# Causal heads: products of probabilities with values issued four steps at a time, ten places for probabilities

## Chip, cores and metric

The kernel runs on one core of one Trainium2 chip. The metric is device time in microseconds (us) of one execution; lower is better. The median of three runs before the change is 5221.52 us (5220.62 to 5223.0).

## The reference

The program is a chain of eight layers on 4096 rows of 128 numbers, each a residual update `x = x + layer(layernorm(x))`: graph layers that multiply with a 4096 x 4096 adjacency matrix, and expert layers between them. The change is in the fourth one, `_L1_ffn_ref`, an attention with a causal mask. With 4 heads of width 32, 4 query sets ("experts") per head and s = 4096:

```python
sx = einsum('bsh,ndh->bnsd', x, hl_w) + hl_b
q  = einsum('bnsd,neod->bneso', sx, wq); k, v = ... sx, wk / wv
scores = einsum('bnesd,bntd->bnest', q, k) * d ** 0.5 + causal
att = softmax(scores, axis=-1)
qkv = einsum('bnest,bntd->bnesd', att, v)
# then: gate softmax over the 4 query sets, mix, residual, layernorm,
# a small two-layer network with layernorm, a gate over the heads
```

So there are 16 causal attentions of 4096 x 4096 with keys and values of width 32, and some small per-row work after each.

## The kernel before, in words

Rows are in 32 tiles of 128; four tiles make a group of 512, and there are 8 groups (`G`). `heads_stage` (from L1669) is one block in which five engines walk through one list of events that the class `Schedule` writes; each engine executes its own part of each event, in the order of the list, and waits on semaphores for the others. The list is fixed when the program is built.

A *unit* is one head, one group of 512 query rows (`sg`) and one query set: 128 units. Two neighbouring units make a *pair* `w` (64 pairs), four units (two pairs) make one of 32 `STEPS` ("st"). The events are:

- `M` (L1727): one block of scores, 128 queries x up to 512 keys, fp16, for the row maximum. TensorE writes it to one of three banks of PSUM, 4, 5 and 6 (`RING`), and VectorE takes the maximum (L2075). TensorE may overwrite a bank when the maximum three before has been read (`m_read`). There are 2304 of these. Blocks on the diagonal are 128, 256, 384 or 512 wide and get the mask in a second matmul (L1737).
- After the last block of a unit VectorE reduces the partial maxima (L2079), GpSimd splits the negated maximum into three fp16 parts (L1944 to L1950), and `T` (L1740) turns them with TensorE; ScalarE copies them into rows 96 to 98 of the query operand (L1866). `T` comes 14 blocks (`TURN_LAG`) after the unit's last `M`.
- `E` (L1748): one *step* of a pair: one tile of 128 keys against 512 queries, once for each of the two units, fp16, into the three banks 0, 1 and 2 (`SCORE_BANKS`). ScalarE takes the exponential into `PT` (L1876), which has `SLOTS` places, one for each step; TensorE may write a score bank when the exponential three before is done. There are 1152 steps, with two exponentials each.
- `A` (L1766): the step's two products with the values, fp32. Unit 0 writes the lower and unit 1 the upper 64 partitions of the one bank `OUT`. Each is two entries in the profile. ScalarE must be done with the step's exponentials (`exped`); a place of `PT` is free again when `pv_done` says that its products are done.
- After the last `A` of a pair ScalarE copies `OUT` (L1883), and `O` (L1780) turns the result with four transposes; VectorE then divides (L2088 to L2094).
- After every second pair come `G` (L1788: four transposes of the attention output; ScalarE copies them, L1887), `H` (L1797: products with the gate weights, which read that copy; VectorE L2102 to L2107), and `Z`, six pieces of GpSimd work.
- `X`, five `Q` and `V` (L1706 to L1726) project the next group's queries, keys and values, one piece a step. ScalarE makes two copies of each `Q` (L1858, L1861), GpSimd subtracts (L1938).
- In the last head also `P`, `R`, `K`, `S`, `Y`, `U`, `W`, `F`, the small network and the gate. `R` reads what ScalarE copied of `P`, `W` what it copied of `U`.

`T`, `O`, `G`, `H`, `X`, `Q`, `V`, `P`, `R`, `S`, `U` and `W` share a single bank of PSUM, 3 (`SIDE`): each waits on TensorE until the one before has been read.

`Schedule.__init__` (L1564) writes the list. For each step it appends `E`, one block `M` (`maxima(goal - 1)`), at most one projection piece, perhaps a close, and one more `M` (`maxima(goal)`); the maxima run up to 84 blocks (`FULL_LEAD`) ahead of the exponentials. A close (`_close`, L1655) takes finished steps from the list `waiting`, appends their `A`, then entries of the queues `late` (`G`, `H`, `Z` with `None` as spacers) and `mixing` (the last head's network), and the `O` that is owed from a pair whose last `A` was in the close before. A close happens when more than `DELAY + 1` = 5 steps wait, and takes two: so after every second step there are two `A`, and the event list repeats `M E M M E M` between them. VectorE walks the same list, except that an `M` which follows `O`, `V`, `S` or `W` is put ahead of it (`dve_events`).

The maxima, the exponentials, the products and all TensorE work of the stage are in order within their engine: an instruction of TensorE that waits holds up everything behind it.

Of the kernel before, what the change touches and what calls it, by code (L numbers as in the profile page):

```python
# [34 lines left out]
class Core:  # L35


    def __init__(self, nc, ctx):
        self.nc, self.ctx, self.n, self.sems = nc, ctx, 0, []
        self.x = self.keep("x_nat", [P, T, D])  # L40
        self.xn = self.keep("x_normed", [P, T, D])
        self.xT = self.keep("x_normedT", [P, N])
        self.ident = self.keep("ident", [P, P])
        self.ident16 = self.keep("ident16", [P, P], FP16)
        self.deg = self.keep("deg", [P, T])
        self.banks = ctx.enter_context(nc.psum_tensor("banks", [P, 8, GW], FP32))
        self.psum = [self.banks[:, i, :] for i in range(8)]
# [1417 lines left out]
EPS_HEAD = 1e-8  # L1465
MASKED, MASK_UNIT = -60000.0, 64.0
VW = 2 * HD
SLOTS = 8
FIRST_LEAD, FULL_LEAD = 22, 84
TURN_LAG = 14  # L1470
DELAY = 4
# [8 lines left out]
class HeadTiles:  # L1480


    def __init__(self, core, own):
        nc = core.nc

        def sb(name, shape, dt=FP32):
            return own.enter_context(nc.sbuf_tensor("l1f_" + name, shape, dt))
# [18 lines left out]
        self.sx, self.kept = sb("sx", [P, XBUFS, GT, HD]), sb("kept", [P, XBUFS, GT, HD])  # L1506
        self.PT = sb("PT", [P, SLOTS, 2, GW])
        self.oT = sb("oT", [2 * VW, 2, GW])
# [52 lines left out]
class Schedule:  # L1561


    def __init__(self):  # L1564
        self.units = [(n, sg, e) for n in range(HEADS) for sg in range(G) for e in range(QS)]
        blocks = [("M", u, r, c) for u, (n, sg, e) in enumerate(self.units) for r in range(GT) for c in range(sg + 1)]
        ends = {}
        for i, x in enumerate(blocks):
            ends[x[1]] = i + 1
        ev, waiting, k, m, turned, projected = [], [], 0, 0, 0, 0  # L1570
        self.late, self.mixing, self.owed = [], [], None

        def projection(st):
            return [("X", st)] + [("Q", st, e) for e in range(QS + 1)] + [("V", st)]

        def maxima(upto):

            nonlocal m, turned
            while m < min(upto, len(blocks)) and blocks[m][1] // QS < projected:
                ev.append(blocks[m])  # L1580
                m += 1
                if turned < len(self.units) and m >= min(ends[turned] + TURN_LAG, len(blocks)):
                    ev.append(("T", turned))
                    turned += 1

        for st in range(2):
            ev.extend(projection(st))
        projected = 2
        coming = []
        maxima(FIRST_LEAD)  # L1590
        for w in range(len(self.units) // 2):
            n, sg, e = self.units[2 * w]
            if e == 0 and w // 2 + 2 < STEPS:
                coming += [projection(w // 2 + 2)[0], None, None, None] + projection(w // 2 + 2)[1:]
            for j in range(GT * (sg + 1)):
                if j == 0:
                    maxima(ends[2 * w + 1])
                    while turned <= 2 * w + 1:
                        ev.append(("T", turned))
                        turned += 1  # L1600
                ev.append(("E", w, j, k))
                waiting.append(("A", w, j, k))
                k += 1
                goal = 2 * k + min(FULL_LEAD, FIRST_LEAD + k)
                maxima(goal - 1)
                if coming:
                    piece = coming.pop(0)
                    if piece is not None:
                        ev.append(piece)
                        projected += piece[0] == "V"  # L1610
                if len(waiting) > DELAY + 1:
                    self._close(ev, waiting.pop(0), waiting.pop(0))
                maxima(goal)
        while waiting:
            self._close(ev, waiting.pop(0), waiting.pop(0))
        if self.owed is not None:
            self._turn_back(ev)
        while self.late or self.mixing:
            self._pop(ev, self.late or self.mixing)
        self.events = ev  # L1620

        self.maxima = [x for x in ev if x[0] == "M"]
        self.side = [x for x in ev if x[0] in "TOGHXQVPRSUW"]
        self.users = [x for x in ev if x[0] in "MTOGHXQVPRSUW"]
        self.turn = {x: i for xs in (self.maxima, self.side) for i, x in enumerate(xs)}
        self.rank = {}
        seen = dict.fromkeys("MTOGHXQVPRSUW", 0)
        for x in self.users:
            seen[x[0]] += 1
            self.rank[x] = seen[x[0]]  # L1630

        self.dve_events = list(ev)
        for i in range(len(ev) - 1):
            if ev[i][0] in "OVSW" and ev[i + 1][0] == "M":
                self.dve_events[i:i + 2] = [ev[i + 1], ev[i]]
# [16 lines left out]
            self.late += [None, ("G", st), None, ("H", st)] + [("Z", st, i) for i in range(Z_PIECES)]  # L1652
        self.owed = None

    def _close(self, ev, a, b):  # L1655

        ev += [a, b]
        _, w, j, _k = b
        for _ in range(1 + (len(self.late) > 5)):
            self._pop(ev, self.late)  # L1660
        for _ in range(2):
            self._pop(ev, self.mixing)
        if self.owed is not None:
            self._turn_back(ev)
        if j == GT * (self.units[2 * w][1] + 1) - 1:
            self.owed = w


def heads_stage(core, h):  # L1669
# [19 lines left out]
    with nc.Block() as block:  # L1689
        @block.tensor  # L1690
        def _(pe):
# [13 lines left out]
            for x in sch.events:  # L1705
# [60 lines left out]
                elif x[0] == "A":  # L1766
# [8 lines left out]
                    for ee in range(2):  # L1775
                        last = nc.tensor.matmul(core.psum[OUT][ee * VW:(ee + 1) * VW, lo:GW], h.V[:, n % 2, j, :],  # L1776
                                                h.PT[:, k % SLOTS, ee, lo:GW], start=(j == 0),
                                                stop=(j == GT * sg + GT - 1), skip_group_check=True)
# [65 lines left out]
        def _(act):  # L1844
            for x in sch.events:
# [22 lines left out]
                elif x[0] == "E":  # L1868
                    _, w, j, k = x
                    if k >= SLOTS:  # L1870
                        act.wait_ge(s["pv_done"], k + 1 - SLOTS)
                    lo = max(0, j - GT * sch.units[2 * w][1]) * P
                    for ee in range(2):
                        b = 2 * k + ee
                        act.wait_ge(s["s_full"], b + 1)
                        nc.scalar.activation(h.PT[:, k % SLOTS, ee, lo:GW], core.psum[b % SCORE_BANKS][:, lo:GW], ACT.Exp,  # L1876
                                             scale=ROOT).then_inc(s["exped"], 1)
# [422 lines left out]
```

## Time and profile before

| | |
|---|---|
| median of three runs | 5221.52 us |
| the profiled execution's own time | 5223.22 us |
| its span, first to last instruction | 5221.4 us |
| busy in the span: TensorE, VectorE, ScalarE, GpSimd | 87%, 65%, 56%, 22% |
| mean granted TensorE clock | 0.933 |
| maxima L2075 | 1366.1 us in 2304 |
| exponentials L1876 | 1134.4 us in 2304 |
| products with values L1776 | 1067.2 us in 4608 entries |
| scores for maxima L1734 | 808.4 us in 2304 |
| scores for exponentials L1760 | 697.5 us in 2304 |

The heads stage reaches from about 1195 to 3810 us of the span. The profile's time of one matmul includes its way through the array, so matmuls that follow each other overlap in the records: how far two starts lie apart tells what TensorE is held for. "PE" is the matmuls, "PEld" the loading of weights, "DVE" VectorE, "ACT" ScalarE, "POOL" GpSimd. In a timeline the number after the start is the time to the end of the last of the merged instructions, and the bracket is the idle time of that engine before it with what ended it.

### The profile page before, as it was taken

How to read it: one execution, taken by the hardware profiler on the slowest of the kernel's cores; microseconds unless marked ns; L12 is line 12 of the kernel's file. 1: busy time of each engine (PE TensorE's matmuls, PEld its weight loads, DVE VectorE, ACT ScalarE, POOL GpSimd, SP SyncE). 2: the span in 40 equal slices, each digit the busy share in tenths (PEclk: the TensorE clock that was granted, in tenths of full speed). 3: DMA queues.
4: the chain of work that ended last, by engine and by line, in shares of the span. 5: the costliest groups of instructions: out<-in, count | busy, mean ns of one | idle time of the engine just before them, and what ended most of it. 6: DMA issues, size and time to landing. Idle time of an engine off the chain costs nothing. (4 is left out here: it accounts for less than half of the span.)

```text
span 5221.4 us, 81951 instructions
## 1 busy us (share of the span) xinstructions
PE 4516.9 (87%) x29008; PEld 2592.7 (50%) x29008; DVE 3402.7 (65%) x5380; ACT 2908.5 (56%) x4561; POOL 1138.0 (22%) x1938
## 2 busy tenths in 40 slices
PE   7778879958999989999899998999949887785998
PEld 3666668843333333333333333333338884574665
DVE  8875579946666456664566635566459986887554
ACT  6644467735555646556465664555536654564555
POOL 6100000023221233112331123443100000002555
PEclk9988999978999979999799997999969998897999
DMA  2750134400000000000000000000024420392000
GB/s 89 259 211 0 65 113 161 168 12 1 1 1 1 1 1 1 1 1 1 1 1 1 1 1 1 1 1 1 1 97 161 162 95 13 132 335 81 0 0 16
DMA packets 33685, 285.75 MB, mean 55 GB/s; under 512 B 5989, under 2 KB 14069, under 8 KB 16810
## 3 DMA queue, kind: packets, MB, share of 16 engines
q1 hardware_dynamic: 33450, 282.82, 14.8%
q8 instruction: 123, 2.02, 0.2%
q14 instruction: 112, 0.92, 0.1%
HBM read 280.71 MB, written 2.10 MB: 54 GB/s over the span
## 5 line engine op out<-in xcount | busy, mean ns | idle before, releaser
L2075 DVE TENSOR_REDUCE l1f_pm<-banks 128x1 f32<-128x512 f32 (+3 forms) x2304 | 1366.1, 641 | 708.1 <-PE banks L1734 423.7
L1876 ACT ACTIVATE l1f_PT<-banks 128x512 f32<-128x512 f32 (+3 forms) x2304 | 1134.4, 563 | 883.8 <-PE banks L1760 676.5
L1776 PE MATMUL banks<-l1f_PT,l1f_V 128*64 128x512 f32 (+3 forms) x4608 | 1067.2, 585 | 0.0
L1734 PE MATMUL banks<-l1f_kT,l1f_qT 96*128 96x512 f16 (+3 forms) x2304 | 808.4, 387 | 32.7 <-DVE l1f_pm L2075 31.0
L1760 PE MATMUL banks<-l1f_qT,l1f_kT 99*128 99x512 f16 (+3 forms) x2304 | 697.5, 369 | 22.9 <-ACT l1f_PT L1876 19.8
L1776 PEld LDWEIGHTS banks<-l1f_PT,l1f_V 128*64 128x64 f32 x4608 | 287.0, 139 | 504.4 <-issue 255.2
L1734 PEld LDWEIGHTS banks<-l1f_kT,l1f_qT 96*128 96x128 f16 x2304 | 228.3, 101 | 510.3 <-DVE l1f_pm L2075 297.8
L1760 PEld LDWEIGHTS banks<-l1f_qT,l1f_kT 99*128 99x128 f16 x2304 | 216.5, 99 | 309.3 <-ACT l1f_PT L1876 180.6
L1342 PE MATMUL banks<-l2g_R,l2a_PT 128*128 128x129 f32 x2048 | 258.0, 279 | 31.8 <-ACT l2a_PT L1273 27.9
L1342 PEld LDWEIGHTS banks<-l2g_R,l2a_PT 128*128 128x128 f32 x2048 | 241.2, 193 | 45.2 <-ACT l2a_PT L1273 38.8
L1342 PE MATMUL banks<-l1g_R,l1a_PT 128*128 128x129 f32 x2048 | 252.4, 276 | 11.2 <-PE banks L1327 9.0
L607 POOL TENSOR_TENSOR l3e_halves<-l3e_hid,l3e_halves 128x512 f16<-128x512 f32 (+1 forms) x192 | 221.7, 1156 | 177.9 <-ACT l3e_halves L556 160.2
L1342 PEld LDWEIGHTS banks<-l1g_R,l1a_PT 128*128 128x128 f32 x2048 | 238.0, 191 | 20.5 <-issue 16.2
L1944 POOL TENSOR_TENSOR l1f_m<-l1f_nm,l1f_zero 128x4 f16<-128x4 f32 x128 | 27.6, 215 | 944.3 <-DVEq L2080 941.7
L620 DVE SCALAR_TENSOR_TENSOR l3e_hid<-banks,l3e_sil 128x512 f32<-128x512 f32 (+1 forms) x192 | 132.6, 691 | 122.7 <-ACT l3e_sil L595 122.7
L872 PE MATMUL banks<-l0a_Rs,l0a_high 128*128 128x258 f16 x1024 | 177.7, 275 | 38.9 <-DVE l0a_low L896 38.9
L595 ACT ACTIVATE l3e_sil<-banks 128x512 f32<-128x512 f32 (+1 forms) x192 | 114.4, 596 | 168.0 <-PE banks L286 168.0
L872 PE MATMUL banks<-l3a_Rs,l3a_high 128*128 128x256 f16 x1024 | 175.9, 275 | 36.5 <-DVE l3a_low L896 36.5
L1938 POOL TENSOR_TENSOR l1f_qT<-l1f_rest,l1f_qT 32x512 f16<-32x512 f32 x128 | 147.3, 1151 | 246.4 <-ACT l1f_rest L1861 242.5
L224 PE MATMUL banks<-ident,x_normed 128*128 128x128 f32 x256 | 49.0, 380 | 168.3 <-DVE x_normed L193 168.3
L1273 ACT ACTIVATE l2a_PT<-banks 128x1024 f32<-128x1024 f32 x128 | 128.6, 1020 | 108.9 <-PE banks L1327 101.8
L286 PE MATMUL banks<-l3f_xs,l3f_w1s 128*128 (+1 forms) x576 | 156.6, 381 | 34.9 <-ACTq L589 34.9
(449 smaller groups left out, 7944.6 us busy)
## 6 DMA issues: line engine op xcount, KB each, us to landing
l0a_tiles<-adjT_dram SPq DMA_DIRECT2D x32, 2048.0 KB, 8.1
l1a_tiles<-adj_dram SPq DMA_DIRECT2D x32, 2048.0 KB, 8.1
l2a_tiles<-adj_dram SPq DMA_DIRECT2D x32, 2048.0 KB, 8.0
l3a_tiles<-adjT_dram SPq DMA_DIRECT2D x32, 2048.0 KB, 8.8
l3f_w<-L_ffn_w_dram SPq DMA_DIRECT2D x2, 1364.0 KB
out_dram<-x_nat SPq DMA_DIRECT2D x1, 2048.0 KB, 8.7
l2f_w<-L_ffn_expert_w_dram SPq DMA_DIRECT2D x3, 384.0 KB, 5.1
l0f_w<-L_ffn_W_dram SPq DMA_DIRECT2D x1, 1024.0 KB, 5.6
```

Source lines behind the costliest of these rows:

```text
L286: last = nc.tensor.matmul(out, a[:, ka, a_cols], b[:, kb, b_cols], start=(i == 0), stop=(i == 2))
L607: nc.gpsimd.tensor_tensor(halves[0:m, b, c, 1, :], hid[0:m, b, c, :], halves[0:m, b, c, 0, :], ALU.subtract).then_inc(split, 1)
L620: nc.vector.scalar_tensor_tensor(hid[0:m, s % 2, c, :], core.psum[C + c][0:m, :], 1.0 / WEIGHT_UNIT, sil[0:m, c, :], ALU.mult, ALU.mult).t ...
L872: last = nc.tensor.matmul(core.psum[q % 2][:, 0:2 * width], high[:, q % S, block_j], Rs[:, j, :, :].rearrange("p k w -> p (k w)"), start=( ...
L1273: nc.scalar.activation(PT[:, 2 * b:2 * b + 2, :], core.banks[:, 2 * (b % 2):2 * (b % 2) + 2, :], ACT.Exp if leaky else ACT.Copy).then_inc( ...
L1342: last = nc.tensor.matmul(core.psum[4 + q % OB][:, 0:D + 1], PT[:, j // GT, j % GT * P:(j % GT + 1) * P], R[:, j, :], start=(j == 0), stop ...
L1734: last = nc.tensor.matmul(bank[:, 0:width], h.qT[0:STACK, u // QS % QBUFS, e, r * P:(r + 1) * P], h.kT[0:STACK, n % 2, c * GW:c * GW + wid ...
L1760: last = nc.tensor.matmul(bank[:, lo:GW], h.kT[:, n % 2, j * P:(j + 1) * P], h.qT[:, w // 2 % QBUFS, e + ee, lo:GW], start=True, stop=not ...
L1776: last = nc.tensor.matmul(core.psum[OUT][ee * VW:(ee + 1) * VW, lo:GW], h.V[:, n % 2, j, :], h.PT[:, k % SLOTS, ee, lo:GW], start=(j == 0) ...
L1876: nc.scalar.activation(h.PT[:, k % SLOTS, ee, lo:GW], core.psum[b % SCORE_BANKS][:, lo:GW], ACT.Exp, scale=ROOT).then_inc(s["exped"], 1)
L1938: nc.gpsimd.tensor_tensor(dst, h.rest[lo:lo + HD, sch.rank[x] % 2, :], dst, ALU.subtract)
L2075: nc.vector.tensor_reduce(h.pm[:, r, c:c + 1], ring_bank(x)[:, 0:width], AX.X, ALU.max).then_inc(s["m_read"], 1)
```

## The change

The close happens when more than `DELAY + 3` = 7 steps wait, and takes four steps; a close takes twice as many entries from `late` (2 or 4 instead of 1 or 2) and `mixing` (4 instead of 2). `PT` has ten places instead of eight. The two `while waiting` loops at the end take four as well. A pair has 4 x (sg + 1) steps, so four closed together always belong to one pair.

```diff
-SLOTS = 8
+SLOTS = 10
...
-                if len(waiting) > DELAY + 1:
-                    self._close(ev, waiting.pop(0), waiting.pop(0))
+                if len(waiting) > DELAY + 3:
+                    self._close(ev, waiting.pop(0), waiting.pop(0), waiting.pop(0), waiting.pop(0))
                 maxima(goal)
         while waiting:
-            self._close(ev, waiting.pop(0), waiting.pop(0))
+            self._close(ev, waiting.pop(0), waiting.pop(0), waiting.pop(0), waiting.pop(0))
...
-    def _close(self, ev, a, b):
-
-        ev += [a, b]
-        _, w, j, _k = b
-        for _ in range(1 + (len(self.late) > 5)):
+    def _close(self, ev, *four):
+
+        ev += four
+        _, w, j, _k = four[-1]
+        for _ in range(2 + 2 * (len(self.late) > 5)):
             self._pop(ev, self.late)
-        for _ in range(2):
+        for _ in range(4):
             self._pop(ev, self.mixing)
         if self.owed is not None:
             self._turn_back(ev)
```

The event list becomes: four `A`, then `G`/`H`/`Z` and others, perhaps `O`, then `M E M M E M M E M M E M` (with `T` and projection pieces in between), then the next four `A`. The instructions themselves, their number and their operands are the same, except for the size of `PT`.

## Rows read from the trace of the kernel before

**Rows 1.** The profile's table of engines: busy us (share) xinstructions.
```profile
PE 4516.9 (87%) x29008; PEld 2592.7 (50%) x29008; DVE 3402.7 (65%) x5380; ACT 2908.5 (56%) x4561; POOL 1138.0 (22%) x1938
```

**Rows 2.** Stretches: us, busy (x) of PE, PEld, DVE, ACT, POOL, clock, DMA, GB/s.
```profile
1195.00:3810.00 2615.00, 2435.11 (x11898) 918.47 (x11898) 1497.46 (x2845) 1466.77 (x2925) 729.43 (x1598) 0.95 0.00 1
1835.00:1951.00 116.00, 99.32 (x420) 40.41 (x419) 65.23 (x134) 49.18 (x96) 42.70 (x94) 0.75 0.00 1
1951.00:2480.00 529.00, 504.56 (x2552) 186.36 (x2550) 306.51 (x570) 320.23 (x640) 123.69 (x292) 1.00 0.00 1
```

**Rows 3.** Timeline of PE, one plain round: start, us, engine, line, operation.
```profile
2079.48 1.94 PE L1776 MATMUL banks<-l1f_PT,l1f_V 128*64 128x512 f32 x8
2081.35 0.39 PE L1734 MATMUL banks<-l1f_kT,l1f_qT 96*128 96x512 f16 x1
2081.58 0.60 PE L1760 MATMUL banks<-l1f_qT,l1f_kT 99*128 99x512 f16 x2
2082.01 0.60 PE L1734 MATMUL banks<-l1f_kT,l1f_qT 96*128 96x512 f16 x2
2082.45 0.65 PE L1760 MATMUL banks<-l1f_qT,l1f_kT 99*128 99x512 f16 x2
2082.93 0.38 PE L1734 MATMUL banks<-l1f_kT,l1f_qT 96*128 96x512 f16 x1
2083.24 1.94 PE L1776 MATMUL banks<-l1f_PT,l1f_V 128*64 128x512 f32 x8
```

**Rows 4.** The same round on DVE, ACT and PEld.
```profile
2081.78 2.54 DVE L2075 TENSOR_REDUCE l1f_pm<-banks 128x1 f32<-128x512 f32 x4 [1.50 <-PE banks L1734]
2082.05 2.06 ACT L1876 ACTIVATE l1f_PT<-banks 128x512 f32<-128x512 f32 x4 [1.70 <-PE banks L1760]
2082.70 0.10 PEld L1760 LDWEIGHTS banks<-l1f_qT,l1f_kT 99*128 99x128 f16 x1 [0.38 <-ACT l1f_PT L1876]
```

**Rows 5.** Timeline of PEld inside one group of products.
```profile
2310.48 0.14 PEld L1776 LDWEIGHTS banks<-l1f_PT,l1f_V 128*64 128x64 f32 x2 [0.28 <-ACT l1f_PT L1876]
2310.91 0.14 PEld L1776 LDWEIGHTS banks<-l1f_PT,l1f_V 128*64 128x64 f32 x2 [0.29 <-issue]
```

**Rows 6.** DVE and PEld of a round that has six maxima.
```profile
1267.23 2.22 DVE L2075 TENSOR_REDUCE l1f_pm<-banks 128x1 f32<-128x512 f32 x4 [0.36 <-PE banks L1734]
1267.97 0.10 PEld L1734 LDWEIGHTS banks<-l1f_kT,l1f_qT 96*128 96x128 f16 x1 [0.38 <-DVE l1f_pm L2075]
1268.57 0.10 PEld L1734 LDWEIGHTS banks<-l1f_kT,l1f_qT 96*128 96x128 f16 x1 [0.48 <-DVE l1f_pm L2075]
```

**Rows 7.** Timeline of DVE in a round with O.
```profile
2301.09 0.20 DVE L2088 RECIPROCAL l1f_rec<-banks 128x8 f32<-128x8 f32 x1
2302.22 1.88 DVE L2075 TENSOR_REDUCE l1f_pm<-banks 128x1 f32<-128x512 f32 x3
```

**Rows 8.** Timeline of PE, ACT and DVE around G and H.
```profile
2712.25 0.66 PE L1793 MATMUL banks<-ident,l1f_at 128*128 128x128 f32 x4
2712.74 0.38 PE L1734 MATMUL banks<-l1f_kT,l1f_qT 96*128 96x512 f16 x1
2712.94 0.60 ACT L1887 ACTIVATE l1f_atT<-banks 128x512 f32<-128x512 f32 x1 [0.77 <-PE banks L1793]
...
2715.65 1.10 PE L1722 MATMUL banks<-l1f_wvi,l1f_sx 32*128 32x64 f32 x8 [0.78 <-ACT l1f_rest L1861]
...
2719.47 0.38 PE L1734 MATMUL banks<-l1f_kT,l1f_qT 96*128 96x512 f16 x1
...
2720.24 0.68 DVE L2075 TENSOR_REDUCE l1f_pm<-banks 128x1 f32<-128x512 f32 x1
```

**Rows 9.** Groups of instructions by line and form.
```profile
L2075 DVE TENSOR_REDUCE l1f_pm<-banks 128x1 f32<-128x512 f32 x1920 | 1239.3, 686 | 586.4 <-PE banks L1734 423.7 <-PE banks L1737 144.7
L1866 ACT ACTIVATE l1f_qT<-banks 3x512 f16<-3x512 f32 x128 | 75.5, 590 | 131.6 <-PE banks L1745 129.5
L1861 ACT ACTIVATE l1f_rest<-banks 32x512 f32<-32x512 f32 x160 | 94.1, 588 | 5.1 <-POOLq L1939 3.2
```

## The prediction

> **What bounds the kernel now.** I read the table of engines first: TensorE is busy 87% of the span, no other engine over 65% [rows 1]. The chain that ended last only tells of the last expert layer, so the stage is read from stretches: the heads stage takes 2615 us, half of the span, with TensorE 2435 us busy, VectorE 1497 and ScalarE 1467 [rows 2]. In the long middle of a head TensorE is 505 of 529 us busy at the full clock, 2.4 GHz; between two heads, where maxima alone run, the clock is 0.75 on average [rows 2].
>
> Busy time overlaps, so I go to the timeline of one plain round, two steps [rows 3]. From the start of the products at 2079.48 to the next scores at 2081.35 are 1.87 us; from there to the next products at 2083.24 are 1.89 us. A round is 3.76 us, so two rounds (four steps) take 7.52 us. Score matmuls follow each other at 0.215 us (2081.58 to 2082.01 for two). A pass of the products, both units side by side, takes 0.43 us [rows 5], and two steps have four passes, 1.72 us of the 1.87. Between the last score matmul (2082.93) and the products are 0.31 us instead of 0.215. So a changeover into products and out again costs 0.15 + 0.10 = 0.25 us, and only 0.05 us of the round is a wait, the fourth E behind ScalarE [rows 4].
>
> VectorE starts a maximum 0.43 us after its matmul started (2081.35 to 2081.78), and one every (2.54 - 0.69)/3 = 0.62 us when it has work [rows 4, 9]. A round needs four, 2.5 of 3.76 us. ScalarE starts 0.47 us after its matmul, then one exponential every 0.49 us, (2.06 - 0.60)/3, four in 3.76 us. Neither is a bound on average. What they do need is the time in which TensorE multiplies with values: the score matmuls come faster than they are read, and only three banks for each lie between.
>
> **The change, part by part.** *Changeovers.* 1152 steps in groups of two are 576 changeovers, in groups of four 288. Removed: 288 x 0.25 = 72 us.
>
> *The longer run of scores.* Between two groups of products there are now eight M and eight E where there were four and four. TensorE could write the eighth M at 15 x 0.215 = 3.2 us of the section. But an M waits for the maximum three before it. When it has to, its weights load 0.74 us after that maximum started: in a round with six maxima the DVE row starts at 1267.23 and the waiting load at 1267.97, and the next waits again until 1268.57 [rows 6]. That is the present kernel showing what a longer run does. So the eighth M needs the fifth maximum, which starts at 0.43 + 4 x 0.62 = 2.91, and begins at 2.91 + 0.74 = 3.65. With the 0.31 to the products the section is 3.96 us. The products of four steps take 1.87 + 1.72 = 3.59. Together 7.55 us against 7.52: the changeover is paid back in waits. One maximum in six is on the diagonal and may be narrower (1920 of 2304 are not [rows 9]); where a narrow one is among the first four of a section, the wait is up to 0.3 us shorter. I take 0.1 us for a third of the 288 groups: **-10 us** for both parts. Bounds: if VectorE's spacing did not bind, -72 us and the 0.05 us waits of the fourth E, -86; if ScalarE's eight exponentials and VectorE's maxima delay each other in full, by another 0.15 us a group, +43.
>
> *O.* VectorE puts three instructions for O between the first and the second maximum: 2301.09 to 2302.22, 1.13 us [rows 7]. Before, the fourth M did not need the second maximum, and the products that followed hid it all. Now the fifth to eighth M do: second maximum at 1.05 + 1.13, fifth 1.86 later, the eighth M at 4.78 instead of 3.65. So +1.1 us for a pair. For half of the 64 pairs the section also holds Q and V, before which TensorE waits anyway for ScalarE (0.78 us before V [rows 8]) and VectorE catches up: 0.3 us there. 32 x 1.1 + 32 x 0.3 = **+45 us**. Bounds 15 and 70.
>
> *G and H.* `late` is None, G, None, H, six Z. Ten entries are more than five, so the first close now takes four: G and H at once, where a close and two steps lay between. H needs the copy of G's result. G starts at 2712.25, the next matmul could at 2712.74, but the copy starts at 2712.94, takes 0.60 and is seen at about 2713.59 [rows 8]: 0.85 us in which TensorE waits, right after the products, with both rings empty, so nothing covers it. 32 x 0.85 = **+27 us**. H's three VectorE instructions also delay the first maximum: 0.77 us after its matmul instead of 0.43 (2719.47 to 2720.24) [rows 8], and the chain of five carries it on: 32 x 0.34 = **+11 us**.
>
> *The last head's network.* Four entries at a time put P with R and U with W into one close, each with a ScalarE copy between, as G and H: 7 groups x 2 x 0.85 = **+12 us**. K runs on VectorE during the products: nothing.
>
> *T.* Its ScalarE copy, 0.59 us [rows 9], comes before later exponentials. Eight exponentials in a section: the eighth E needs the fifth, 0.47 + 4 x 0.49 + 0.65 after the first E (0.65 by 2082.05 to 2082.70 [rows 4]), 3.1 us, which lies under VectorE's bound; with T before it, 0.3 us over. In half of the cases this adds to what a T cost: **+5 us** for 128, bounds -5 and +25.
>
> *Q.* ScalarE makes two copies of 0.59 us for each of five Q [rows 9], and the next Q waits for the bank. A step with Q is then bound by ScalarE at about 2.15 us, and the four now in one section have a single group of products to hide behind: the first three steps' exponentials are hidden either way, about 0.4 us more for each of 31 projections: **+12 us**, bounds -15 and +60.
>
> *Scores without maxima.* About 40 rounds (the last 84 blocks' lead, and the end of each head) have E alone. Fourth E at 0.47 + 0.65 = 1.12 in a section of two steps, eighth at 3.08 in one of four; with 0.31 and the products: 2 x (1.43 + 1.87) = 6.60 before, 3.39 + 3.59 = 6.98 after, 20 x 0.38 = **+7 us**.
>
> *Ten places.* The exponentials of step k need the products of step k-10, issued one whole group before: no wait. Where E is issued, the step's own exponentials are four steps old or more when their products come: no wait there either. Nothing.
>
> **The sum**: -10 + 45 + 27 + 11 + 12 + 5 + 12 + 7 = +109 us. The profiled execution took 5223.22 us (span 5221.4, 1.8 us around it), 1.7 above the median of the runs shown. So 5332 on its scale, 5331 on the median's; I say **5330 us**.
>
> Weighed against a rule of the Trainium skill: "TensorEngine Tiling (Array Packing)", Key Properties, says that changing the tiling mode drains TensorE. The products use half-width column tiles, the scores do not, and the 0.10 us lost on the way in and 0.15 on the way out agree. By that rule alone the change saves 72 us; by the rows the waits take it back.
>
> **Rivals.** *The rings don't bind.* If VectorE and ScalarE keep up inside a longer section, the changeovers and small waits are won, -86, and G to H, H and the network still cost +50: 5223 - 36 = 5187. For: average load of both is under 70%. Against: the waits in [rows 6]. It decides below a spacing of about 0.5 us a maximum. Chance 0.14.
>
> *A draw.* The plain sections win 20 to 40 us more than I say, since many hold a narrow block, and O is mostly hidden by other waits: -45, +20, +50 - 25: about 5223. Chance 0.12.
>
> *Clustering behind ScalarE and GpSimd.* Four Z pieces at once hold GpSimd, so Q's subtractions and T's parts come late; and O, T, Q in one section add instead of overlapping. One late chain of 2 us for each of 31 projections adds 62: 5390. For: Q's copies already meet late GpSimd (3.2 us in [rows 9], so little). Chance 0.17.
>
> *The clock rises.* From rows: 0.95 over 2615 us is 0.05 x 2 x 2615 = 260 us at half speed, and twice as fast in them would save up to 130. Yet the loss lies between heads (0.75 there, 1.00 inside [rows 2]), where the change moves little. A quarter of it won gives 5300; with the waits smaller too, 5190. Chance 0.04. The Trainium skill, "Perfetto Trace Analysis", Matmul Optimizations, says that power follows use and that matmuls should run back to back in batches, which is this rival's rule; no batch here grows where the clock is low.
>
> **How the numbers follow.** My forecast has 0.53. Its own range, from the bounds of O, Q and the sections, is 5285 to 5380. The cases below it and the one above widen 8 in 10 to 5195 to 5395. About 0.2% (10 us) is what a measurement of this kernel can tell from no change. Faster: the rings' case, the clock's, and a little of the draw, 0.20. Same: most of the draw, 0.10. Slower: 0.70, with the forecast and the clustering.
>
> **What would show it.** In the changed kernel's timeline a plain group of products takes 3.6 us, with sections of 3.8 to 4.0 us, not 3.5; loads of L1734 behind L2075 wait in every section, at the seventh M above all; sections with O take 5.1 us and more besides the transposes; between G and H are 0.9 us of idle TensorE. The prediction is wrong if plain sections last 3.5 us, or if TensorE does not wait between G and H.

## The result, and the profile after

The changed kernel takes 5444.96 us, median of 4 runs (5441.3 to 5447.08), against 5221.28 us for the kernel before on the same chip: a ratio of 1.0427, 95% interval 1.0409 to 1.0445. The change costs 224 us. The forecast was 109 us and the sign was right; the measured time lies outside the range, which ended at 5395. Most of the 115 us beyond the forecast turns out to be TensorE's clock: a version that keeps the clock up is 87 us faster.

The page of the changed kernel, the lines that answer to [rows 1] and to the table before it:

```profile
span 5444.4 us, 81949 instructions
PE 4633.7 (85%) x29008; PEld 2644.7 (49%) x29008; DVE 3383.6 (62%) x5380; ACT 2901.4 (53%) x4561; POOL 1130.2 (21%) x1938
PEclk9989999969999979999799997888978998897999
L2075 DVE TENSOR_REDUCE l1f_pm<-banks 128x1 f32<-128x512 f32 (+3 forms) x2304 | 1351.2, 639 | 831.7 <-PE banks L1734 582.3
L1876 ACT ACTIVATE l1f_PT<-banks 128x512 f32<-128x512 f32 (+3 forms) x2304 | 1122.9, 569 | 914.0 <-PE banks L1760 670.9
L1776 PE MATMUL banks<-l1f_PT,l1f_V 128*64 128x512 f32 (+3 forms) x4608 | 1047.0, 599 | 0.0
```

No engine has more work than before: VectorE, ScalarE and GpSimd are 19, 7 and 8 us less busy. TensorE's number of instructions is the same, but its busy time rose by 117 us, although the products themselves (L1776) fell from 1067.2 to 1047.0. An engine with the same work and more busy time runs slower or overlaps less. The stage by stretches of the trace, as in [rows 2], shows which:

```profile
1195.00:4035.00 2840.00, 2553.01 (x11890) 974.12 (x11890) 1479.10 (x2846) 1459.60 (x2924) 722.04 (x1598) 0.90 0.00 1
2313.63:2351.00 37.37, 31.86 (x136) 12.28 (x134) 16.16 (x34) 20.43 (x38) 5.83 (x6) 0.82 0.00 1
```

The stage grew from 2615 to 2840 us, so the whole loss is in it, and its mean clock fell from 0.95 to 0.90. Summed over the clock's records between the first and last exponential, 550 us of the stage are granted at 1.2 GHz where 267 were. The second row is one stretch inside a head of the changed kernel, three groups of four steps with the queries' projection, O, V, G and H. It has a mean clock of 0.82. The same twelve steps of the same head in the kernel before took 31.52 us at 0.95:

```profile
2234.28:2265.80 31.52, 27.98 (x135) 11.04 (x133) 16.57 (x34) 20.03 (x39) 11.12 (x17) 0.95 0.00 1
```

A plain stretch went as computed. One section between products, and one group of products a little later, changed kernel, timelines of PE and of the engines it waits for:

```profile
2354.54 0.39 PE L1734 MATMUL banks<-l1f_kT,l1f_qT 96*128 96x512 f16 x1
2354.97 3.93 DVE L2075 TENSOR_REDUCE l1f_pm<-banks 128x1 f32<-128x512 f32 x7 [2.17 <-PE banks L1734]
2355.24 3.62 ACT L1876 ACTIVATE l1f_PT<-banks 128x512 f32<-128x512 f32 x7 [3.37 <-PE banks L1760]
2356.87 0.10 PEld L1760 LDWEIGHTS banks<-l1f_qT,l1f_kT 99*128 99x128 f16 x1 [0.33 <-ACT l1f_PT L1876]
2357.56 0.10 PEld L1734 LDWEIGHTS banks<-l1f_kT,l1f_qT 96*128 96x128 f16 x1 [0.50 <-DVE l1f_pm L2075]
2358.53 0.20 PEld L1776 LDWEIGHTS banks<-l1f_PT,l1f_V 128*64 128x64 f32 x4 [0.42 <-ACT l1f_PT L1876]
...
2374.23 3.65 PE L1776 MATMUL banks<-l1f_PT,l1f_V 128*64 128x512 f32 x16
2377.82 0.39 PE L1734 MATMUL banks<-l1f_kT,l1f_qT 96*128 96x512 f16 x1
```

Four steps' products take 3.59 us (2374.23 to 2377.82, computed 3.59), the section 3.99 us (2354.54 to 2358.53, computed 3.96). VectorE and ScalarE each work through it without a pause, seven instructions in one merged row (the eighth starts behind the end of the window), and TensorE waits now for one and now for the other. One of these seven maxima, the fifth, is only 128 wide, so 3.93 us is less than seven full ones take; the seventh M, which the last wait of VectorE's chain holds, needs the fourth. Against 7.52 us for two plain rounds of [rows 3] that is 7.58: the changeover saved is paid back in waits.

The stretch at a clock of 0.82 looks like this, PE alone:

```profile
2318.86 0.42 PE L1716 MATMUL banks<-l1f_sxs,l1f_wqs 96*96 96x512 f16 x1 [0.80 <-ACT l1f_rest L1861]
2321.05 0.42 PE L1716 MATMUL banks<-l1f_sxs,l1f_wqs 96*96 96x512 f16 x1 [0.91 <-ACT l1f_rest L1861]
2323.24 0.61 PE L1745 MATMUL banks<-ident,l1f_m 128*128 128x128 f16 x4 [1.61 <-ACT l1f_rest L1861]
...
2325.48 5.24 PE L1776 MATMUL banks<-l1f_PT,l1f_V 128*64 128x512 f32 x16
2330.65 0.65 PE L1785 MATMUL banks<-ident,l1f_oT 128*128 128x128 f32 x4
...
2332.92 0.42 PE L1716 MATMUL banks<-l1f_sxs,l1f_wks 96*96 96x512 f16 x1 [0.74 <-DVE l1f_at L2091]
...
2334.62 1.15 PE L1722 MATMUL banks<-l1f_wvi,l1f_sx 32*128 32x64 f32 x8 [0.41 <-ACT l1f_rest L1861]
...
2339.22 5.20 PE L1776 MATMUL banks<-l1f_PT,l1f_V 128*64 128x512 f32 x16
2344.35 0.66 PE L1793 MATMUL banks<-ident,l1f_at 128*128 128x128 f32 x4
2345.78 1.03 PE L1802 MATMUL banks<-l1f_gw,l1f_atT 128*128 128x4 f32 x8 [0.78 <-ACT l1f_atT L1887]
```

The two groups of products take 5.17 and 5.13 us from their start to the next instruction, where the plain one took 3.59. The clock's records grant 1.2 GHz from 2321.9 to 2328.7 and from 2335.5 to 2342.4. The first fall comes after waits of 0.8 and 0.9 us ahead of Q and inside the third, the 1.6 us ahead of T, with no group of products between them. The second comes after 0.74 us, in which the last Q waits until VectorE has read what O wrote, and 0.41 us ahead of V. So a wait can be paid twice: once as itself, and again when the long group behind it runs at half speed. The kernel before has such a place too, smaller: in the same head, after waits of 0.80, 0.75 and 1.12 us with a group of products between the first two, its clock is at 1.2 GHz from 2244.2 to 2247.6 us. The last row is H behind G, with TensorE idle between them as forecast: of the 1.43 us between 2344.35 and 2345.78 G needs 0.49, and 0.94 are wait (0.85 forecast).

To see where 224 us are, I cut both traces at the same steps (start of the step's first exponential) and grouped the changed kernel's sections by what side work its event list has in them. Of 288 sections the last is left out, and the first eight steps, before the rhythm starts, are not compared.

```
side work in the section      sections  before us  after us  difference  at 1.2 GHz before, after
O, Q, V                           17      182.9     252.7      +69.8          3    92
G, H                              13       99.6     127.7      +28.1          0    48
O, T                              18      139.6     155.7      +16.1          0     0
T                                 35      269.0     282.8      +13.8          3     3
O, Q, no maxima                    3       85.0      97.5      +12.6         49    77
Q, T                              13      181.7     193.1      +11.4         20    68
none                              79      595.4     604.9       +9.6          7     2
O                                  5       39.2      48.3       +9.2          0     0
long bursts of maxima              6      157.4     148.9       -8.5        112    87
X                                 13       90.8      98.1       +7.3          0     0
all others                                                      about +56
```

The rows O Q V, G H, and O Q without maxima, all with much low time after the change, hold half of the loss. "All others" have some 100 us of the added low time too. Two things limit what a row says. The cut at an exponential lies behind the products and the side work that follow the section's last score. So TensorE's wait between G and H falls into the section before the one whose list has them: 17 of the 29 recorded waits of this kind lie in the row O, Q, V and none in G, H, whose +28.1 us come with 48 us at 1.2 GHz. And cut at the starts of the products instead, the 79 sections without side work come out 5.5 us shorter and not 9.6 longer.

### The profile page after: what moved, and what is told of

Its sections match the earlier page's. It is cut to its first block and busy times, and to the rows that moved or that the text cites. A ratio compares the mean times of both kernels' runs of the same rounds, so it can differ in the third digit from the quotient of the medians.

```text
span 5444.4 us, 81949 instructions
## 1 busy us (share of the span) xinstructions
PE 4633.7 (85%) x29008; PEld 2644.7 (49%) x29008; DVE 3383.6 (62%) x5380; ACT 2901.4 (53%) x4561; POOL 1130.2 (21%) x1938
## 5 line engine op out<-in xcount | busy, mean ns | idle before, releaser
L2075 DVE TENSOR_REDUCE l1f_pm<-banks 128x1 f32<-128x512 f32 (+3 forms) x2304 | 1351.2, 639 | 831.7 <-PE banks L1734 582.3
L1876 ACT ACTIVATE l1f_PT<-banks 128x512 f32<-128x512 f32 (+3 forms) x2304 | 1122.9, 569 | 914.0 <-PE banks L1760 670.9
L1776 PE MATMUL banks<-l1f_PT,l1f_V 128*64 128x512 f32 (+3 forms) x4608 | 1047.0, 599 | 0.0
L1734 PE MATMUL banks<-l1f_kT,l1f_qT 96*128 96x512 f16 (+3 forms) x2304 | 842.4, 405 | 62.6 <-DVE l1f_pm L2075 53.0
L1760 PE MATMUL banks<-l1f_qT,l1f_kT 99*128 99x512 f16 (+3 forms) x2304 | 753.1, 387 | 49.8 <-ACT l1f_PT L1876 39.0
L1776 PEld LDWEIGHTS banks<-l1f_PT,l1f_V 128*64 128x64 f32 x4608 | 324.4, 146 | 616.4 <-issue 434.3
L1760 PEld LDWEIGHTS banks<-l1f_qT,l1f_kT 99*128 99x128 f16 x2304 | 228.7, 102 | 358.0 <-ACT l1f_PT L1876 228.0
```

Of the source, the lines that this page charges most:

```text
L1734: last = nc.tensor.matmul(bank[:, 0:width], h.qT[0:STACK, u // QS % QBUFS, e, r * P:(r + 1) * P], h.kT[0:STACK, n % 2, c * GW:c * GW + wid ...
L1760: last = nc.tensor.matmul(bank[:, lo:GW], h.kT[:, n % 2, j * P:(j + 1) * P], h.qT[:, w // 2 % QBUFS, e + ee, lo:GW], start=True, stop=not ...
L2075: nc.vector.tensor_reduce(h.pm[:, r, c:c + 1], ring_bank(x)[:, 0:width], AX.X, ALU.max).then_inc(s["m_read"], 1)
```

## The experiments

Each kernel was run beside the kernel before on the same chip (5220.9 to 5222.7 us). In the expectations theory A is that waits alone make the loss, as the prediction added them up, and theory B that the clock makes the larger part of it. Code is cut at "...". "Time at 1.2 GHz" is the sum over the clock's records between the first and the last exponential.

**Products alone, side events alone.** The change has two halves. The first kernel groups four steps' products but keeps `late`, `mixing` and O after every second step:

```diff
                 if len(waiting) > DELAY + 3:
                     self._close(ev, waiting.pop(0), waiting.pop(0), waiting.pop(0), waiting.pop(0))
+                elif k % 2 == 0 and k > DELAY:
+                    self._close(ev)
```
(with `SLOTS = 10`, the old numbers of pops in `_close`, and an empty close behind each group of the last loop)

> The kernel before with four steps' products together and ten places, but the entries of late and mixing, and O, still after every second step as before. Theory A (waits as summed in the prediction: sections bound by the chain of maxima, O in front of it): plain sections as in the changed kernel, 7.55 us for four steps, O still costs about 1 us each, G and H apart again: 5221 - 10 + 45 + 24 = about 5280 us. Theory B (the larger part of the loss is the clock: TensorE's time at 1.2 GHz in the stage went from 264 to 551 us, set off where long waits meet): 5280 if the low time falls back to near 264 us here, about 5370 if the longer sections with Q and V set it off by themselves. Rival C (grouping the products is the gain, and the grouping of side events the whole loss): below 5221, about 5160.

Measured: 5408.14 us, ratio 1.0357 (1.0337 to 1.0378), +186 us; 557 us at 1.2 GHz. The second keeps two steps' products and moves the side events:

```diff
     def _close(self, ev, a, b):
...
         ev += [a, b]
         _, w, j, _k = b
-        for _ in range(1 + (len(self.late) > 5)):
-            self._pop(ev, self.late)
-        for _ in range(2):
-            self._pop(ev, self.mixing)
-        if self.owed is not None:
-            self._turn_back(ev)
+        if _k % 4 == 3:
+            for _ in range(2 + 2 * (len(self.late) > 5)):
+                self._pop(ev, self.late)
+            for _ in range(4):
+                self._pop(ev, self.mixing)
+            if self.owed is not None:
+                self._turn_back(ev)
```

> The kernel before with products after every second step and eight places, but late, mixing (in double number) and O only after every fourth step. Theory A: only G to H, H and the network's pairs: 5221 + 50 = about 5270 us, O hidden as before. Theory B: if two events in one place set off the low clock, about 5350 with over 450 us of the stage at 1.2 GHz; if not, 5270 with about 270. Rival C (side events are the whole loss): about 5440.

Measured: 5286.82 us, ratio 1.0121 (1.0102 to 1.0141), +64 us; 301 us at 1.2 GHz. So the side events cost a little more than was computed for them (50), and hardly touch the clock: 34 us more of low time are worth half of that, 17 us, at most. Grouping the products, which was computed at +59 with its share of O, T and Q, costs three times as much, more than either theory gave it, and brings the whole fall of the clock with it. Rival C of the first run falls: grouping products is no gain that something else eats. In that kernel the sections with Q lost most: those with Q and T went from 181.7 to 223.6 us with 109 us at 1.2 GHz instead of 20.

**G and H apart.**

```diff
-            self.late += [None, ("G", st), None, ("H", st)] + [("Z", st, i) for i in range(Z_PIECES)]
+            self.late += [None, ("G", st), None, None, None, ("H", st)] + [("Z", st, i) for i in range(Z_PIECES)]
```

> The changed kernel with two more spacers between G and H in late, so that they fall into two closes. Theory A: -27 us of waits, 5445 - 27 = about 5418. Theory B: the section with G and H took 11.7 to 12.1 us where 10.2 were computed, and the clock is low in it; if the wait between G and H, added to those around Q and V before it, sets the low clock off, the low periods go as well and it is 5340 to 5380; if Q and V do it alone, 5418.

Measured: 5415.48 us, ratio 1.0375 (1.0354 to 1.0395), 29 us less than the changed kernel, where "32 x 0.85 = 27 us" were expected. The wait itself is in the traces: TensorE idles 0.78 us ahead of H in 29 recorded places of the changed kernel, and in one of this one. But the time at 1.2 GHz fell as well, from 550 to 485 us, so a part of the 29 us may be the clock's. Most of the low time stays without that wait; it is not what sets it off, or only for a small part.

**Eight places.** `SLOTS = 8` in the changed kernel.

> The changed kernel with eight places for probabilities. Theory A: no exponential waits for a place either way, 5440 to 5450. Rival: ten places were needed, over 5470.

Measured: 5442.87 us (two runs, 5433.58 and 5452.16), ratio 1.0421 (1.0390 to 1.0451), within the interval of the changed kernel. The two runs lie 18 us apart, so this shows no effect of ten places down to some 10 us, and no more.

**The clock itself: idle work in the waits.** TensorE gets matmuls whose results are overwritten, just ahead of the instructions at which it waits:

```diff
...
+            def filler(i, n):
...
+                x = upcoming[i]                  # the next M in the list
+                bank = ring_wait(x)              # waits until that bank is free
+                for m in range(n):
+                    nc.tensor.matmul(bank[:, m % 4 * P:(m % 4 + 1) * P], core.ident16[:, :],
+                                     h.unit[:, :], start=True, stop=True)
...
+                if x[0] == "H":
+                    filler(i, 12)
+                elif x[0] in "QV":
+                    filler(i, 8)
```

> The changed kernel with idle work for TensorE where it waits: 12 matmuls of 128 x 128 (about 0.66 us) ahead of each H and 8 (0.44 us) ahead of each Q and V, written to the next M's bank, which M overwrites. It adds about 100 us of TensorE work in all, most of it inside waits. Theory B (the clock): the time at 1.2 GHz in the stage falls from 551 us to under 350, and the kernel gets faster although it does more, 5340 to 5400. Theory A (waits alone): the waits are as long as before and what does not fit in them is added, 5445 to 5480.

Measured: 5357.99 us, ratio 1.0263 (1.0243 to 1.0283). A kernel that does everything the changed one does and some 1800 matmuls more is 87 us faster. The time at 1.2 GHz fell from 550 to 246 us. The stage, and the same twelve steps as above, now with a clock of 1.00, by stretches:

```profile
1195.00:3946.00 2751.00, 2527.79 (x13691) 1046.73 (x13689) 1476.92 (x2843) 1459.97 (x2925) 722.37 (x1598) 0.96 0.00 1
2273.36:2305.50 32.14, 29.36 (x194) 14.41 (x192) 16.05 (x34) 20.21 (x38) 5.75 (x6) 1.00 0.00 1
```

The products in it, from the timeline of PE (L1797 is the products' line in this version):

```profile
2284.37 0.38 PE L1737 MATMUL banks<-l1f_sxs,l1f_wqs 96*96 96x512 f16 x1
2284.68 3.65 PE L1797 MATMUL banks<-l1f_PT,l1f_V 128*64 128x512 f32 x16
2288.27 0.66 PE L1806 MATMUL banks<-ident,l1f_oT 128*128 128x128 f32 x4
```

37.37 us became 32.14, and the products 5.17 us became 3.59. This separates the two theories: by waits alone, added work can't make the kernel faster. What is left of the distance to the kernel before is 137 us, filler included, and the forecast of the waits was 109. The advice of the Trainium skill in "Perfetto Trace Analysis", Matmul Optimizations, to issue matmuls back to back in batches agrees with the filler; making one kind of batch longer did the opposite here, since it gathered the waits between batches.

**Is VectorE's chain the bound of the long section?** Each maximum reads half of its columns, and the exponentials' scale is a tenth; number and order of instructions are unchanged.

```diff
-                    nc.vector.tensor_reduce(h.pm[:, r, c:c + 1], ring_bank(x)[:, 0:width],
+                    nc.vector.tensor_reduce(h.pm[:, r, c:c + 1], ring_bank(x)[:, 0:width // 2],
```

> The changed kernel with each maximum reading only the left half of its block (and a smaller scale in the exponentials against overflow; same number and size of instructions otherwise), so VectorE starts one every 0.35 instead of 0.62 us. Theory A (the chain of maxima bounds the long section): a plain four steps fall from 7.58 to about 7.15 us and O's extra 1.1 us mostly goes: 5445 - 100 to 150 = about 5320. Rival (the products or ScalarE bound the section): plain sections stay at 7.5 us, 5430 or more.

> The same halved maxima in the kernel before: there the products hide VectorE. Theory A: 5205 to 5220, so that the distance between the two kernels shrinks from 223 to about 110 us. Rival (maxima bound both alike): 5120 or less.

Measured: the changed kernel 5309.76 us, ratio 1.0170 (1.0150 to 1.0190), and the kernel before 5143.43 us, 0.9851 (0.9832 to 0.9870). The changed kernel's total (-135) would pass for theory A, but the kernel before (-78) lies between what A and its rival gave, and the time at 1.2 GHz fell in both, from 550 to 344 us and from 267 to 142, so the totals mix waits and clock. The sections are clearer: a plain four steps take 7.44 us, not the 7.15 expected. There ScalarE holds TensorE, in the version with halved maxima:

```profile
2292.58 0.43 DVE L2075 TENSOR_REDUCE l1f_pm<-banks 128x1 f32<-128x256 f32 x1 [3.48 <-PE banks L1734]
2292.85 3.54 ACT L1876 ACTIVATE l1f_PT<-banks 128x512 f32<-128x512 f32 x7 [3.32 <-PE banks L1760]
2294.48 0.10 PEld L1760 LDWEIGHTS banks<-l1f_qT,l1f_kT 99*128 99x128 f16 x1 [0.37 <-ACT l1f_PT L1876]
2295.46 0.10 PEld L1760 LDWEIGHTS banks<-l1f_qT,l1f_kT 99*128 99x128 f16 x1 [0.40 <-ACT l1f_PT L1876]
```

VectorE now pauses, ScalarE does not, and every wait is for an exponential. So the section has two chains almost equally long, 7.58 us by both and 7.44 by ScalarE's alone. About half of the gain of the kernel before is elsewhere: its longest pause of the exponentials between two heads, the burst of maxima, fell from 34.4 to 35.5 us to about 26.8 us in each of three places, and a second one behind it from 20.3 to 15.3. The clock there rose, over the same 26 steps from 0.76 to 0.90. The distance between the two kernels went from 224 to 166 us and not to the 110 expected.

**T's copy on VectorE.** With two chains, the section with a T (8.18 us in the most frequent case, and with halved maxima too) looked like one that ScalarE alone holds.

```diff
-                elif x[0] == "T":                       # in ScalarE's list
...
-                    nc.scalar.activation(h.qT[STACK:STACK + 3, u // QS % QBUFS, u % QS, :],
-                                         ring_bank(x)[STACK:STACK + 3, :], ACT.Copy).then_inc(s["mt_read"], 1)
+                elif x[0] == "T":                       # in VectorE's list
...
+                    nc.vector.tensor_copy(h.qT[STACK:STACK + 3, u // QS % QBUFS, u % QS, :],
+                                          ring_bank(x)[STACK:STACK + 3, :]).then_inc(s["mt_read"], 1)
```
An `M` that follows `T` is put ahead of it in VectorE's list.

> The changed kernel with the copy of T on VectorE instead of ScalarE (128 copies, ahead of it the M that follows). The section with a T takes 8.18 us in the changed kernel and a plain one 7.58; with halved maxima it was 8.18 too, so ScalarE's chain bounds it: 0.59 us of copy ahead of the fifth exponential. Theory A: with the copy gone the section falls to 7.8 (VectorE's chain has it instead, but shorter), 128 x 0.3 to 0.4 = 40 to 50 us: 5395 to 5410. Rival (the copy is not what is late, the wait moves to VectorE in full): 5435 to 5450.

Measured: 5474.95 us, ratio 1.0487 (1.0467 to 1.0508), 30 us more. My expectation fell, by more than its rival allowed. The trace of this version in such a section:

```profile
2379.18 0.70 DVE L2079 CAST l1f_qT<-banks 3x512 f16<-3x512 f32 x1
2379.91 2.22 DVE L2070 TENSOR_REDUCE l1f_pm<-banks 128x1 f32<-128x512 f32 x4
2380.65 0.10 PEld L1734 LDWEIGHTS banks<-l1f_kT,l1f_qT 96*128 96x128 f16 x1 [1.31 <-DVE l1f_pm L2070]
2380.65 0.39 PE L1734 MATMUL banks<-l1f_kT,l1f_qT 96*128 96x512 f16 x1 [0.82 <-DVE l1f_pm L2070]
```

The copy takes 0.70 us on VectorE (0.59 on ScalarE), it sits in the chain of maxima, and TensorE idles 0.82 us. Sections with T alone take 8.35 us in the median, where the changed kernel has 8.14. VectorE's chain has no room for the copy either.

**Projections spread out.** For groups from sg = 4 on, each Q and V is followed by three spacers, so one comes in four steps instead of one in each.

```diff
-                coming += [projection(w // 2 + 2)[0], None, None, None] + projection(w // 2 + 2)[1:]
+                coming += [projection(w // 2 + 2)[0], None, None, None]
+                for piece in projection(w // 2 + 2)[1:]:
+                    coming += [piece] + [None] * (3 if sg >= 4 else 0)
```

> The kernel before with three spacers behind each Q and V in the projections of the groups from sg = 4 on, so that one comes in four steps instead of one in each. Theory A: the waits of TensorE ahead of Q (0.8 us and more, since a Q needs two copies of ScalarE of the one before) go for 16 of 32 projections; about 2 to 3 us each: 5175 to 5195, faster than both kernels. Rival: the waits only move, 5215 to 5225.

> The changed kernel with the spacers behind Q and V for groups from sg = 4 on. Theory B (waits ahead of four Q in one section are what brings the clock down): the low time of 551 us in the stage falls by about 15 us for each of 15 projections, to about 350, and the kernel gains more than the one before did by the same edit (41 us): 5445 - 80 to 110 = about 5350. Theory A (waits alone): the same 41 us or less, 5400 to 5410.

Measured: on the kernel before 5180.01 us, ratio 0.9922 (0.9902 to 0.9941), 41 us faster than the kernel before; 236 us at 1.2 GHz. On the changed kernel 5405.45 us, ratio 1.0353 (1.0332 to 1.0373), 40 us less than without. That is inside theory A's range and misses theory B's 5350. The low time, expected at about 350 us, is still 441.

The groups that the edit touches tell more. In those of sg = 4 to 6, over the four heads, the low time is 27 us in the kernel before and 174 in the changed one, half of all that the change adds; the edit brings it to 71. For every other sg it stayed within 4 us. So the Q close together do set off low time where they stand. The other half of what was added lies below sg = 4, where the edit does nothing, and in sg = 7, where it leaves 31 of 34 us. For sg = 4 to 6 of the second head the low time went to zero, and the distance to the kernel before shrank from 9.8, 8.0 and 8.9 us a group to 4.6, 4.9 and 3.6. But the kernel before gains from the same edit. Against its spread version, with no low time on either side, the distance is 5.9, 7.4 and 7.2 us: that much is left to waits. Spreading is worth the same 40 us in both kernels, and is no cure for the changed one.

**Two more on the faster version.**

> The kernel before with the spacers and with T's copy on VectorE. In the kernel before a T costs 0.17 us in a section (3.93 against 3.76), so at most 20 us are there: 5160 to 5180 if VectorE hides the copy behind the products, 5180 to 5195 if it delays maxima.

Measured: 5203.11 us, ratio 0.9965 (0.9952 to 0.9978): 23 us slower than the spread version without it, and outside the 5160 to 5195 expected, so the copy belongs on ScalarE there too.

> The kernel before with the spacers and with idle TensorE work ahead of H, Q and V as in the filled version of the changed kernel. In the kernel before only 264 us of the stage are at 1.2 GHz, most of it between heads, where maxima run alone and VectorE is the bound; so theory B expects little to win and the added work to cost: H has no wait there, 32 x 0.66 = 21 us, and part of 192 x 0.44: 5190 to 5230. If idle work pays in itself, below 5170.

Measured: 5218.00 us, ratio 0.9997 (0.9987 to 1.0008). The time at 1.2 GHz fell further, from 236 to 178 us, and still the kernel lost 38 us. Where TensorE hardly waits, idle work costs more than the clock gives back; it is a test, not a remedy.

## Why the prediction was right and wrong

**Right in the section, not in the term: plain sections.** The products of four steps and the section came out within 0.03 us. The term of -10 us for all 288 groups does not follow from its own figures: 7.55 against 7.52 is 9 us more over 288 groups, less 10 for the narrow blocks, about -1. Measured were +9.6 us in the 79 sections without side work, or -5.5 by the other cut, so near nothing either way. The size was computed from VectorE's chain alone; the run with halved maxima shows ScalarE's only 0.14 us behind it. Sections with exponentials alone, forecast at +7, lost 5.3 us in 17.

**Right for O by itself.** A section with O and nothing else takes 9.15 us in the changed kernel's long groups: 7.58, 0.49 for the transposes and 1.08; 1.1 was the step. There are only five such sections. The 18 with O and T lost 0.9 us each for both together, so the 1.1 does not hold for every pair.

**Right: G to H.** The step was 0.85 us; 0.94 were measured between G and H. Taking them apart gave 29 us where 27 were forecast, with some of the clock in it. With H's delay and the network, 50 were forecast for all side events, and side_four_only measured 64.

**Without a term: X.** Its 13 sections lost 7.3 us, with no low time in them, and the sum had nothing for it.

**Mis-sized: T.** +5 us forecast; by the step's own words, 0.3 us more in half of 128 cases, it would be up to 19. The 35 sections with T alone lost 0.39 us each (13.8 us), less 0.12 for being a longer section. Over 128 that would be some 35 us, an estimate. The step had eight exponentials "under VectorE's bound" and only the copy reaching over it; with the two chains almost equal there was no such room.

**Failed: "Where the change moves little", the clock.** I saw that the stage ran at 0.95 and at 1.00 inside a head, and priced only a rise, as a rival at 0.04. That it could fall inside a head had no term in the sum and no case among the rivals. It is the step that puts the result outside the range. The time at 1.2 GHz rose from 267 to 550 us, and with the waits filled, at 246 us, the changed kernel is at 5358, with 137 us of loss where 109 were forecast. The sign of it was in [rows 2]: the low clock went with TensorE waiting for VectorE between heads, and the change gathers waits. Its price was not.

**Failed in its cause: Q, and the rival of clustering.** The step gave +12 us for 31 projections, with 0.4 us a projection. The waits themselves are near that: in the filled version the 17 sections with O, Q and V lost 29.5 us instead of 69.8 (the waits between G and H are in both), and those with Q alone or with T came out at or below the kernel before. The rival "clustering behind ScalarE and GpSimd" had the place and nearly the total (5390), but not the mechanism: the waits shown ahead of Q and V are for ScalarE's copies and for VectorE, none for GpSimd, and the filled version takes most of its price away. That the number is near is no support for it.

What stays open: how the 87 us divide between products and scores at half speed, and what would be left of the loss if the low time were taken away without adding work. No version had fewer waits ahead of Q for sg = 0 to 3, where some 100 us of the added low time lie. Whether the number of waits, their length or the distance between them decides when the clock falls is not shown either.

## What to carry to other kernels

A ring of three banks between engines of equal speed is hidden by work that needs neither of them, and how often that work comes matters as much as how much there is: count how many blocks lie between two such stretches, not the average load. When two engines read rings side by side, compute both chains; where they were equal here, moving a copy from one to the other made it slower. And wherever a change gathers waits of TensorE in one place, give the clock a term of its own, downwards too: here it took some 87 us, where all the waits together were forecast at 109.

## What the runs showed of the hardware

TensorE's clock fell to 1.2 GHz in the middle of a head, with no long pause before it: after waits of 0.8 and 0.9 us and inside a third of 1.6 us, with scores between them. The same group of products took 3.59 us at full clock and 5.13 to 5.17 when most of it fell in a low stretch. Filling those waits with 8 to 12 small matmuls brought it back, 304 us of low time for 87 us of kernel time. And the way into and out of column-tiled products costs 0.25 us each time between these scores: a group of four steps takes 3.59 us where two groups of two take 3.74, and the other 0.10 is the way in that is saved; "TensorEngine Tiling (Array Packing)", Key Properties, in the Trainium skill says that a change of tiling mode drains the engine, and the rows agree.
